# Two layers of attention and routed experts on one core: Pow between scatters, expert tiles ahead of the last routing, statistics carried with x, more buffers

## The chip, the core and the metric

The kernel runs on one core of a Trainium2 chip. Its engines each have a queue of their own: TensorE (PE, with its weight loads shown as PEld), VectorE (DVE), ScalarE (ACT), GpSimd (POOL) and SyncE (SP, which here only starts DMAs). They meet by semaphores alone. The metric is the device time of one execution in microseconds (us). The engines' order is written out by hand in the kernel; no scheduler moves anything.

## The reference

The input x has 64 sequences of 64 tokens with 128 features, so 4096 tokens. Two layers follow one another, and each has an attention part and a part with 8 experts, of which each token uses one:

```python
x = x + tanh(g_xattn[0]) * attention0(layernorm(x), ctx, ctx)   # scores * d**-0.5
x = x + tanh(g_ffn[0])   * experts0(layernorm(x))               # argmax of x @ centroids.T, F = 512, relu
x = x + tanh(g_xattn[1]) * attention1(layernorm(x), ctx, ctx)
x = x + tanh(g_ffn[1])   * experts1(layernorm(x))               # argmax of a gate, F = 512, gelu
```

`layernorm` here is `(x - mean) / sqrt(var + 1e-5)` without gains; in experts0 a second layer norm with gains and biases of the expert is applied, and the result is weighted by a sigmoid of the winning score; in experts1 it is weighted by the softmax of the winning gate.

## The kernel before

The 4096 tokens are 32 tiles of 128 tokens (`TILES`), in 8 groups of 4 tiles (`G`, `GT`). A layer has two stages.

**Attention** goes group by group (step i handles group i). PE makes the scores of group i, DVE takes the maxima (`nmx`), ACT the exponentials (`pr`), PE transposes them, ACT copies them (`prT`), PE weighs the values (L1056, `pO`), DVE adds the residual (`residual`, L769 and L774, into `ROW`). The group's routing runs one step later: `route_pick` on DVE finds each token's expert and the statistics of the new x (`pinB`, L712), PE counts ranks (`ranks`, L1076), DVE makes each token's slot (`route_slot`), POOL raises the variances to the power -1/2 (`pow_b`, L362; the "Pow"), DVE and ACT make the row's extra columns from that (`route_columns`, `columns`), and POOL scatters each tile's rows to `sorted_rows` in HBM, sorted by expert (`scatter_rows`, L373, one indirect DMA per tile). In DVE's queue `route_columns(i-1)` stands ahead of `residual(i)`, so step i ends only after `pow_b(i-1)`. In layer 1 the column C4 of batch b is made inside `route_pick` of batch b+1 (L693), and a scatter waits for it.

**Experts** (`mlp`) go over 39 tiles of 128 sorted rows (`ST`), each with one expert. SP loads a tile's rows (`load_rows`, L272, into one of `NR` buffers) and its expert's first weights (`load_stage`, L256, 323 KB, one of `NS` buffers). DVE makes `hat` (L893), PE transposes it (L1164), DVE makes `rT` (L907 or L910), PE makes the first product (L1176), ACT the activation `hT` (L549), PE the second product (L1187), DVE `yb` (L919) and `ob` (L926, one of `NO` buffers), and POOL scatters `ob` to its tokens (`scatter_out`, L403). PE's order in iteration i is: transpose of tile i+3, first product of i+2, second product of i. The first 13 tiles (`CHUNK`) hold experts whose rows are known once batch 4 (tiles 0 to 19, `EARLY`) is scattered: `load_rows(0)` waits for these 20 scatters. `load_rows(13)` waits for all 32 and for `fill_pad`. `load_rows(s)` waits for the out scatter of tile s - NR, `make_out(s)` for that of tile s - NO.

Between the layers SP waits for all out scatters and loads x2 again (`load_x`, L226); DVE makes its statistics (`stats_a`, L645 to L650), POOL the power (`pow_a`, L323), DVE the shift (L655), ACT the normalised x (`normalise`, L471), PE the transposes and scores.

In the lines below `s_x` with other endings are semaphores; `pow_b` sits between the second and third scatter of a step:

```python
for i in range(G):
    ...
    if i >= 2: scatter_rows(l, (i - 2) * GT, (i - 2) * GT + 2)
    if i >= 1: pow_b(l, i - 1)
    if i >= 2: scatter_rows(l, (i - 2) * GT + 2, (i - 1) * GT)
```

## Time and profile before

| | us |
|---|---|
| time, median of 3 runs (lowest, highest) | 321.41 (320.45, 324.69) |
| time of the profiled execution | 319.65 |
| its span in the profile | 317.9 |
| PE busy (share) | 267.4 (84%) |
| PEld busy | 234.4 (74%) |
| DVE busy | 211.1 (66%) |
| ACT busy | 189.9 (60%) |
| POOL busy | 181.7 (57%) |

In the timeline layer 0's attention runs up to about 69 us and its expert tiles up to 155 us, layer 1's attention from 159 to 226 us, and its expert tiles to the end. A row of the timeline gives start, duration, engine, line, operation, output and inputs; "[1.45 <-DVE ROW L693]" says that the engine idled 1.45 us before it and that this instruction ended the wait. SPq is SP's queue of DMA issues.

### The profile page before, as it was taken

What the parts mean: (1) busy time and instruction counts of PE and PEld (TensorE: products, weight loads), DVE (VectorE), ACT (ScalarE), POOL (GpSimd) and SP (SyncE); (2) the same over time, 40 slices, a digit from 0 to 9 for tenths busy, and PEclk for the clock granted to TensorE, in tenths of its full rate; (3) what the DMA queues carried; (4) which work ended last, traced back from release to release, by engine and by line L of the source; (5) the groups of instructions that cost most, each with busy time, mean ns of one, the idle gap of its engine ahead of it and who ended that gap; (6) DMA issues with size and microseconds to landing.
All of it is one profiled execution on the core that took longest, in us unless ns stands there. A gap on an engine that the chain in (4) does not pass through costs nothing.

```text
span 317.9 us, 8432 instructions
## 1 busy us (share of the span) xinstructions
PE 267.4 (84%) x2196; PEld 234.4 (74%) x2196; DVE 211.1 (66%) x1056; ACT 189.9 (60%) x606; POOL 181.7 (57%) x200
## 2 busy tenths in 40 slices
PE   7898779647997999999997776795289999999990
PEld 7765556347996899999975454463289999999990
DVE  4899778975744667666678986668556555556550
ACT  2956877633865787778328666663056655655650
POOL 6355888885176454445623367676734746455453
PEclk9999999956999999999999979979559999999997
DMA  7995111288578888884081001115766898888700
GB/s 201 348 423 226 41 37 40 72 239 240 144 231 225 236 258 249 236 235 132 20 235 33 0 31 45 39 40 163 208 181 178 242 276 229 270 240 240 240 29 0
DMA packets 39965, 53.64 MB, mean 169 GB/s; under 512 B 5707, under 2 KB 26321, under 8 KB 39664
## 3 DMA queue, kind: packets, MB, share of 16 engines
q1 hardware_dynamic: 35088, 43.78, 47.7%
q0 software_dynamic: 4544, 8.93, 7.8%
q10 hardware_dynamic: 288, 0.40, 0.5%
q8 instruction: 20, 0.33, 0.4%
...
## 4 chain that ended last, share of the span: by engine, by line
PE 38%; DVE 18%; POOL 14%; issue 13%; DMA 8%; SPq 4%; ACT 3%; POOLq 1%; DVEq 0%; ACTq 0%
PE bank L1176 16%; PE pO L1187 15%; POOL sorted_rows L373 8%; POOL ROW L362 5%; DMA rows<-sorted_rows 4%; DVE ROW L774 3%; DVE bnA L645 3%; PE bank L1164 2%; DVE bnB L666 2%; DMA x_rows<-ob,rows 2%; SPq L217 2%; PE pO L1111 1%; DMA out_dram<-ob,rows 1%; DVE mvA L648 1%; SPq L256 1%
## 5 line engine op out<-in xcount | busy, mean ns | idle before, releaser
L549 ACT ACTIVATE hT<-bank,stage 128x128 f32<-128x128 f32 x312 | 88.6, 367 | 34.7 <-PE bank L1176 34.7
L373 POOL DMA_INDIRECT sorted_rows<-ROW,slot x64 | 63.6, 994 | 43.6 <-issue 15.4
L1176 PE MATMUL bank<-rT,stage 128*128 128x128 f32 x624 | 87.2, 285 | 0.0
L1187 PE MATMUL pO<-W,hT 128*128 x624 | 82.0, 275 | 0.0
L1176 PEld LDWEIGHTS bank<-rT,stage 128*128 128x128 f32 x624 | 79.5, 200 | 1.3 <-DVE rT L907 0.7
L1187 PEld LDWEIGHTS pO<-W,hT 128*128 128x128 f32 x624 | 75.9, 192 | 0.0
L403 POOL DMA_INDIRECT x_rows<-ob,rows x39 | 37.9, 972 | 29.4 <-DVE ob L926 19.7
L403 POOL DMA_INDIRECT out_dram<-ob,rows x39 | 37.9, 972 | 28.8 <-DVE ob L926 17.7
L893 DVE TENSOR_SCALAR hat<-rows 128x128 f32<-128x128 f32 x78 | 27.8, 356 | 37.0 <-DMA rows<-sorted_rows 35.6
L471 ACT ACTIVATE xn<-X,nmA,rA 128x128 f32<-128x128 f32 x64 | 26.3, 483 | 12.0 <-DVE nmA L655 11.8
L1044 PEld LDWEIGHTS bank<-ident,pr 128*64 128x64 f32 x64 | 6.0, 115 | 33.8 <-ACT xg L500 33.7
L557 ACT ACTIVATE x2b<-rows 128x128 f32<-128x128 f32 x39 | 19.3, 496 | 17.7 <-DVE ob L926 17.5
L323 POOL TENSOR_TENSOR rA<-pinA,minus_half 128x4 f32<-128x4 f32 (+1 forms) x12 | 14.8, 1232 | 24.5 <-DVE pinA L650 24.5
L1164 PE MATMUL bank<-ident,hat 128*128 128x128 f32 x78 | 22.9, 294 | 6.5 <-DVE hat L893 5.5
L1044 PE MATMUL bank<-ident,pr 128*64 128x128 f32 x64 | 10.7, 293 | 20.6 <-ACT xg L500 20.6
L919 DVE TENSOR_TENSOR yb<-pO,stage 128x128 f32<-128x128 f32 x78 | 21.9, 281 | 4.4 <-PE pO L1187 4.1
L1056 PE MATMUL pO<-V,prT 128*128 128x137 f32 x128 | 22.5, 326 | 2.6 <-ACT prT L512 2.5
L362 POOL TENSOR_TENSOR ROW<-pinB,minus_half 128x8 f32<-128x8 f32 (+1 forms) x16 | 21.9, 1368 | 4.2 <-DVE pinB L712 4.0
L499 ACT ACTIVATE pr<-bank,nmx 128x64 f32<-128x64 f32 x64 | 14.8, 314 | 12.7 <-DVE nmx L859 12.7
L1056 PEld LDWEIGHTS pO<-V,prT 128*128 128x128 f32 x128 | 19.0, 220 | 3.9 <-ACT prT L512 3.6
L907 DVE TENSOR_SCALAR rT<-bank,stage 128x128 f32<-128x128 f32 x39 | 15.8, 405 | 5.4 <-PE bank L1164 5.1
L774 DVE SCALAR_TENSOR_TENSOR ROW<-pO,rden,X 128x136 f32<-128x136 f32 x64 | 18.5, 352 | 0.6
...
## 6 DMA issues: line engine op xcount, KB each, us to landing
...
sorted_rows<-ROW,slot POOLq DMA_INDIRECT x64, 2.4
```

Source lines behind the costliest of these rows:

```text
L362: pool.tensor_tensor(ROW[:, t0:t1, C0:C0 + both].rearrange("p t c -> p c t"), pinB[:, 0:both, t0:t1], minus_half[:, 0:both, 0:t1 - t0], AL ...
L373: pool.indirect_dma_start(sorted_rows[l], bass.IndirectOffsetOnAxis(ap=slot[:, tt:tt + 1], axis=0), ROW[:, tt, :], None, bounds_check=DUMM ...
L403: pool.indirect_dma_start((x2_rows, out_rows)[l], bass.IndirectOffsetOnAxis(ap=rows[s % NR][:, ID:ID + 1].bitcast(I32), axis=0), ob[s % NO ...
L471: ins = act.activation(xn[c % 2][:, j, :], X[:, tt, 0:D], ACT.Identity, bias=nmA[:, tt:tt + 1], scale=rA[:, tt:tt + 1])
L549: ins = act.activation(hT[s % 3][:, part], pH[s % 3][:, part], func, bias=stage[s % NS][:, F + c:F + c + 1])
L774: ins = dve.scalar_tensor_tensor(ROW[:, tt, 0:D + E], pO4[:, j // 2, j % 2, 0:D + E], rden[:, tt:tt + 1], X[:, tt, :], ALU.mult, ALU.add)
L893: dve.tensor_scalar(hat[s % 3][:, :], r[:, 0:D], r[:, C1:C1 + 1], r[:, C0:C0 + 1], ALU.subtract, ALU.mult).then_inc(s_hat, 1)
L919: dve.tensor_tensor(yb[s % 2][:, :], pO[:, s % 2, 0:D], stage[s % NS][:, F + FC + 2:SW], ALU.add).then_inc(s_yb, 1)
L1056: ins = pe.matmul(pO[:, j // 2, (j % 2) * VW:(j % 2 + 1) * VW], prT[g % 2][:, j, :], v, start=True, stop=True)
L1164: pe.transpose(pX[s % 2][:, 0:P], hat[s % 3][:, :], ident[:, :]).then_inc(s_rt, 1)
L1176: ins = pe.matmul(pH[s % 3][:, part], stage[s % NS][:, part], rT[s % 3][:, :], start=True, stop=True)
L1187: ins = pe.matmul(pO[:, s % 2, 0:D], hT[s % 3][:, c * P:(c + 1) * P], W2[l][:, bass.ds(experts[l][s] * F + c * P, P)], start=c == 0, stop= ...
```

## The change

- **Pow in its place.** A table `SCATTERS` says for each step i from 2 how many scatters go ahead of `pow_b(i-1)` and how many behind it: in layer 0 three ahead and none behind in every step, in layer 1 (0, 2), (2, 1), (3, 1), (3, 1), (3, 1), (3, 0). So 18 and 20 scatters have gone by the end of attention, where it was 24. `tail` sends what is left of tiles 0 to 19, then `pow_b(7)`, then the other 12.
- **Tiles begin ahead.** The routing of the last batch moves from before the expert loop into it, on DVE and on PE: `hat` of tiles 0 and 1 and `rT` of tile 0 now come ahead of `route_pick(7)`; `ranks(7)`, and in layer 0 `prep_value(1)`, come behind the first product of tile 0. `later_counts` and `later_table` move to iterations 1 and 2.
- **Statistics carried.** In layer 0 each output tile gets its statistics on DVE (`bn_stats` after `ob`, `bn_aggr` one iteration later), and the rows written to `x2_rows` have 138 columns (x2, 8 zeros, mean, variance) where they had 128. Layer 1's `stats_a` is then one small addition per group. The out scatter waits for the aggregate (`s_out`), ACT's `x2b` for the addition (`s_add`).
- **First group's normalisation** is split: ACT does two of its four tiles, DVE the other two. PE's filler matmuls (L1105) at the start of layer 1 fall from 3 to 1.
- **Buffers.** `NR` 12 to 16, `NO` 6 to 8. From tile 13 SP issues `load_rows(s)` and then `load_stage(s)`; before, `load_stage(s+1)` followed `load_rows(s)`.

```diff
-    NS, NR, NO = 8, 12, 6
+    NS, NR, NO = 8, 16, 8
+    SCATTERS = (((3, 0),) * 6, ((0, 2), (2, 1), (3, 1), (3, 1), (3, 1), (3, 0)))
...
-                for s in range(NR):
+                for s in range(CHUNK):
                     load_rows(s)
                     if s + 3 < NS:
                         load_stage(s + 3)
                 sp.wait_ge(s_toti, l + 1)
                 for e in range(E):
                     fill_pad(e)
-                    if e % 2:
+                    if e % 2 and NS + e // 2 < CHUNK:
                         load_stage(NS + e // 2)
-                load_stage(CHUNK - 1)
-                for s in range(NR, ST):
+                for s in range(NS + E // 2, CHUNK):
+                    load_stage(s)
+                for s in range(CHUNK, ST):
                     load_rows(s)
-                    if s + 1 < ST:
-                        load_stage(s + 1)
+                    load_stage(s)
...
-                    if i >= 2:
-                        scatter_rows(l, (i - 2) * GT, (i - 2) * GT + 2)
+                    first, past = SCATTERS[l][i - 2] if i >= 2 else (0, 0)
+                    scatter_rows(l, gone, gone + first)
                     if i >= 1:
                         pow_b(l, i - 1)
-                    if i >= 2:
-                        scatter_rows(l, (i - 2) * GT + 2, (i - 1) * GT)
+                    scatter_rows(l, gone + first, gone + first + past)
+                    gone += first + past
...
+            def tail(l, gone):
+                early = BATCHES[EARLY][1]
+                scatter_rows(l, gone, max(early, (NB - 3) * GT))
                 pow_b(l, NB - 1)
-                scatter_rows(l, first + 2, first + 2 * GT)
+                scatter_rows(l, max(early, (NB - 3) * GT), TILES)
...
-                for j in range(GT):
+                for j in range(GT if c else GT // 2):
...
+                if l == 1:
+                    dve.tensor_scalar(pinA[:, tiles_of(g)], X[:, tiles_of(g), XV], EPS, None, ALU.add).then_inc(s_stA, 1)
+                    return
...
-                    dve.scalar_tensor_tensor(ob[s % NO][:, :], yb[s % 2][:, :], r[:, C4:C4 + 1], residue,
-                                             ALU.mult, ALU.add).then_inc(s_out, 1)
-
-                route_pick(l, NB - 1, NB - 2 if l == 1 else None)
-                route_slot(l, NB - 1)
+                    dve.scalar_tensor_tensor(ob[s % NO][:, 0:D], yb[s % 2][:, :], r[:, C4:C4 + 1], residue,
+                                             ALU.mult, ALU.add).then_inc(s_add if l == 0 else s_out, 1)
+                    if l == 0:
+                        dve.wait_ge(s_add, s + 1)
+                        mark(dve.bn_stats(bnO[s % 2][:, :], ob[s % NO][:, 0:D]))
+                        part_of_out[s] = chain[0]
+
+                def out_stats(s):
+                    after(part_of_out[s])
+                    dve.bn_aggr(ob[s % NO][:, XM:XM + 2], bnO[s % 2][:, :]).then_inc(s_out, 1)
+
                 for i in range(-4, ST + 1):
...
+                    if l == 0 and 0 <= i - 2:
+                        out_stats(i - 2)
...
-                    if i == -4:
-                        route_columns(l, NB - 1)
-                    if i == -2:
+                    if i == -3:
+                        route_pick(l, NB - 1, NB - 2 if l == 1 else None)
+                    if i == -1:
+                        route_slot(l, NB - 1)
+                        if l == 1:
+                            route_columns(1, NB - 1)
+                    if i == 0 and l == 0:
+                        route_columns(0, NB - 1)
+                    if i == 1:
                         later_counts(l)
...
-                            fill_time(3)
+                            fill_time(1)
...
-                ranks(l, NB - 1)
-                if l == 0:
-                    prep_value(1)
...
+                    if i == -1:
+                        if l == 0:
+                            prep_value(1)
+                        ranks(l, NB - 1)
```

POOL, the last steps of layer 0's attention and its end, before (each `ROW<-pinB` is a Pow, each DMA row so many tiles' scatters; the `sorted_rows` rows are the scatters to the sorted order, `x_rows` the first outputs):

```order
L362 TENSOR_TENSOR ROW<-pinB,minus_half 128x2x4
L373 DMA sorted_rows<-ROW,slot 33920x144 x4
L362 TENSOR_TENSOR ROW<-pinB,minus_half 128x2x4
L373 DMA sorted_rows<-ROW,slot 33920x144 x4
L362 TENSOR_TENSOR ROW<-pinB,minus_half 128x2x4
L373 DMA sorted_rows<-ROW,slot 33920x144 x6
L403 DMA x_rows<-ob,rows 4096x128 x39
```

The same place after:

```order
L368 TENSOR_TENSOR ROW<-pinB,minus_half 128x2x4
L379 DMA sorted_rows<-ROW,slot 33920x144 x3
L368 TENSOR_TENSOR ROW<-pinB,minus_half 128x2x4
L379 DMA sorted_rows<-ROW,slot 33920x144 x2
L368 TENSOR_TENSOR ROW<-pinB,minus_half 128x2x4
L379 DMA sorted_rows<-ROW,slot 33920x144 x12
L413 DMA x_rows<-ob,rows 4096x138 x39
```

Between two Pows stand three scatters, not four; tiles 18 and 19 stand behind the Pow of batch 6, and twelve scatters behind that of batch 7.

DVE, between the last residual of layer 0 (`ROW<-pO`) and the first instructions of the last batch's pick (`rAi`, `bnB`, `lg`), before:

```order
L769 RECIPROCAL rden<-pO 128x4
L774 SCALAR_TENSOR_TENSOR ROW<-pO,rden,X 128x136 x4
L673 TENSOR_TENSOR rAi<-pinA,rA 128x4
L666 BN_STATS bnB<-ROW 128x6
L681 TENSOR_TENSOR lg<-xg,rAi 128x32
```

and after:

```order
L787 RECIPROCAL rden<-pO 128x4
L792 SCALAR_TENSOR_TENSOR ROW<-pO,rden,X 128x136 x4
L911 TENSOR_SCALAR hat<-rows 128x128 x2
L927 TENSOR_SCALAR rT<-bank,stage 128x128
L691 TENSOR_TENSOR rAi<-pinA,rA 128x4
L684 BN_STATS bnB<-ROW 128x6
L699 TENSOR_TENSOR lg<-xg,rAi 128x32
```

Two `hat` and one `rT`, which need loaded rows, now stand ahead of the pick.

PE at the same place, before (`bank<-oh` and `bank<-base` are the ranks, `bank<-gc,pack` is `prep_value(1)`, `bank<-ident,hat` a transpose, `bank<-rT,stage` a first product):

```order
L1076 MATMUL bank<-oh,before 128x32
L1077 MATMUL bank<-base,ones_b 128x32
L1079 MATMUL bank<-oh,ones_b 128x32
L1079 MATMUL bank<-oh,ones_b 128x24
L1079 MATMUL bank<-oh,ones_b 128x16
L1079 MATMUL bank<-oh,ones_b 128x8
L1084 MATMUL bank<-base,ones_b 128x8
L1086 MATMUL bank<-oh,ones_b 128x8 x5
L974 MATMUL bank<-gc,pack 128x8
L975 MATMUL bank<-gc,pack 128x8
L1164 MATMUL bank<-ident,hat 128x128 x2
L1176 MATMUL bank<-rT,stage 128x128 x4
```

and after:

```order
L1200 MATMUL bank<-ident,hat 128x128 x2
L1212 MATMUL bank<-rT,stage 128x128 x4
L1200 MATMUL bank<-ident,hat 128x128
L1011 MATMUL bank<-gc,pack 128x8
L1012 MATMUL bank<-gc,pack 128x8
L1115 MATMUL bank<-oh,before 128x32
L1116 MATMUL bank<-base,ones_b 128x32
```

The first product of tile 0 now goes ahead of the ranks, that of tile 1 behind them.

## Rows read from the trace of the kernel before

**Rows 1.** busy us (instructions) of PE, PEld, DVE, ACT, POOL; granted clock, DMA, GB/s
```profile
110.00:155.00 45.00, 45.00 (x402) 44.78 (x402) 28.33 (x93) 36.16 (x121) 23.96 (x25) 1.00 0.72 204
...
222.00:232.00 10.00, 2.77 (x22) 2.12 (x21) 5.67 (x38) 0.50 (x3) 7.56 (x9) 0.50 0.72 206
```

**Rows 2.** timeline of POOL, layer 0: start us, us, engine, line, operation
```profile
58.87 1.70 POOL L362 TENSOR_TENSOR ROW<-pinB,minus_half 128x8 f32<-128x8 f32 x1
...
65.64 1.70 POOL L362 TENSOR_TENSOR ROW<-pinB,minus_half 128x8 f32<-128x8 f32 x1
```

**Rows 3.** timeline of DVE, layer 0, between these two Pows
```profile
57.77 0.16 DVE L712 TENSOR_SCALAR pinB<-ROW 128x4 f32<-128x4 f32 x1
...
60.75 0.19 DVE L794 TENSOR_SCALAR taken_end<-fend 1x8 f32<-1x8 f32 x1
```

**Rows 4.** timeline, one round of layer 1; in brackets the idle time before
```profile
216.21 1.06 POOL L362 TENSOR_TENSOR ROW<-pinB,minus_half 128x4 f32<-128x4 f32 x1
...
221.21 0.97 POOL L373 DMA_INDIRECT sorted_rows<-ROW,slot  x1 [1.45 <-DVE ROW L693]
...
221.27 0.17 DVE L712 TENSOR_SCALAR pinB<-ROW 128x4 f32<-128x4 f32 x1
...
223.47 1.05 POOL L362 TENSOR_TENSOR ROW<-pinB,minus_half 128x4 f32<-128x4 f32 x1
```

**Rows 5.** timeline, layer 1, steps 1 and 2 of attention
```profile
177.58 1.21 PE L1056 MATMUL pO<-V,prT 128*128 128x137 f32 x8 [0.26 <-ACT prT L512]
...
180.93 0.17 DVE L769 RECIPROCAL rden<-pO 128x4 f32<-128x4 f32 x1
...
184.79 0.17 DVE L712 TENSOR_SCALAR pinB<-ROW 128x4 f32<-128x4 f32 x1
...
187.09 1.05 POOL L362 TENSOR_TENSOR ROW<-pinB,minus_half 128x4 f32<-128x4 f32 x1
```

**Rows 6.** timeline of POOL and of the SP queue, layer 0
```profile
62.09 0.98 POOL L373 DMA_INDIRECT sorted_rows<-ROW,slot  x1 [0.30 <-issue]
...
66.17 0.33 SPq L272 DMA_DIRECT2D rows<-sorted_rows  x1
...
67.83 0.33 SPq L272 DMA_DIRECT2D rows<-sorted_rows  x1
```

**Rows 7.** one line's view (L272) between 60 and 115 us
```profile
DMA to landing us min/median/max: 1.8/3.2/3.9
```

**Rows 8.** timeline, layer 0, the last batch's routing
```profile
69.10 0.15 DVE L673 TENSOR_TENSOR rAi<-pinA,rA 128x4 f32<-128x4 f32 x1
...
71.20 0.21 PE L1076 MATMUL bank<-oh,before 128*128 128x32 bf16 x1 [3.21 <-DVE oh L707]
...
71.97 0.57 PE L975 MATMUL bank<-gc,pack 128*128 128x8 f32 x2
```

**Rows 9.** timeline, first rT and second product of each layer, last of layer 0
```profile
74.64 0.40 DVE L907 TENSOR_SCALAR rT<-bank,stage 128x128 f32<-128x128 f32 x1
...
79.33 1.06 PE L1187 MATMUL pO<-W,hT 128*128 x8
...
151.78 2.95 PE L1187 MATMUL pO<-W,hT 128*128 x24
...
231.85 0.28 DVE L910 COPY rT<-bank 128x128 f32<-128x128 f32 x1
...
237.90 1.19 PE L1187 MATMUL pO<-W,hT 128*128 x8
```

**Rows 10.** timeline, from the landing of x2 to layer 1's first scores
```profile
162.01 0.87 DVE L645 BATCH_NORM_STATS2 bnA<-X 128x6 f32<-128x128 f32 x4 [1.05 <-DMA X<-x_rows]
...
164.85 1.65 ACT L471 ACTIVATE xn<-X,nmA,rA 128x128 f32<-128x128 f32 x4 [2.21 <-DVE nmA L655]
...
167.99 0.72 PE L1034 MATMUL bank<-K,xnT 128*64 128x72 f32 x16 [0.78 <-ACT xnT L479]
```

**Rows 11.** timeline of DVE, statistics of one tile
```profile
69.81 0.28 DVE L666 BATCH_NORM_STATS2 bnB<-ROW 128x6 f32<-128x128 f32 x1
```

More of the change, by code:

```diff
@@ L654, in shift_a @@
                 dve.wait_ge(s_powA, n(l, g))
-                dve.scalar_tensor_tensor(nmA[:, part], mvA[:, part, 0], -1.0, rA[:, part], ALU.mult, ALU.mult
+                dve.scalar_tensor_tensor(nmA[:, part], mvA[:, part, 0] if l == 0 else X[:, part, XM], -1.0, rA[:, part], ALU.mult, ALU.mult
                                          ).then_inc(s_nm, 1)
+                if g == 0:
+                    dve.wait_ge(s_nm, n(l, 0))
+                    for tt in range(GT // 2, GT):
+                        ins = dve.tensor_scalar(xn[0][:, tt, :], X[:, tt, 0:D], rA[:, tt:tt + 1], nmA[:, tt:tt + 1],
+                                                ALU.mult, ALU.add)
+                    ins.then_inc(s_xnd, 1)
             def route_pick(l, b, scored=None):
```

46 lines of the change are left out of this document (28 added, 18 removed).

## The prediction

> **What bounds the kernel now.** I read the page's busy times first, then the chain that ended last, then the timeline of each stage. No engine is busy throughout, so each stage has to be read by the wait that ends last in it.
>
> The expert tiles are bound by PE: in the middle of layer 0's it is busy for all of 45 us, and its 402 instructions are 402/17 = 23.65 tiles (1 transpose and 8 + 8 halves of products each), so a tile costs 45/23.65 = 1.90 us. DVE has 28.33 us of work there, 1.20 us per tile [rows 1]. Left alone, 39 tiles take from the first second product to the start of the last one 36 x 1.90 + 2 x 0.95 = 70.3 us, since the last two have no first product beside them. Layer 0 takes 151.78 + 2 x 0.95 - 79.33 = 74.4 us [rows 9], so 4.1 us are lost to waits.
>
> Attention in layer 0 is bound by POOL. Pow follows Pow after 65.64 - 58.87 = 6.77 us [rows 2], with four scatters in between. The variances were ready at 57.77 + 0.16 = 57.93 [rows 3], 0.94 us ahead of the Pow at 58.87 [rows 2]: POOL was still scattering.
>
> Attention in layer 1 has a round of 223.47 - 216.21 = 7.26 us, bound by a ring. A scatter idles 1.45 us for C4, which the pick makes; the Pow stands behind two such scatters and starts at 223.47, though its input is there at 221.27 + 0.17 = 221.44 [rows 4]; DVE needs that Pow before its residual, and the next pick comes after that.
>
> Between attention and the tiles of layer 0 PE idles for most of the time (in layer 1's gap it is busy 2.77 us of 10, at a granted clock of 0.50, the 1.2 GHz level [rows 1]).
>
> **The change, part by part.**
>
> *Pow, layer 0.* A scatter costs 0.98 + 0.30 idle = 1.28 us [rows 6]. With three per round POOL needs 6.77 - 1.28 = 5.49 us, and DVE's ring without the late Pow 6.77 - 0.94 = 5.83 us, which is the larger. Up to the Pow of batch 2 the same six scatters have gone by, so nothing changes. Batches 3 and 4 gain 0.94 each. Batch 5 gains nothing: DVE makes the early tile table there until 60.75 + 0.19 = 60.94 [rows 3], after the Pow's end at 60.57. I count nothing for the last round, where the weighed values come late on a slow PE. Sum: -1.9 us at the end of attention, none of which arrives as such, as follows.
>
> *Tiles ahead of the routing, layer 0.* `hat(0)` needs the rows of tile 0, which need scatter 19. Before, this started at 62.09 and the load was issued at 66.17, 4.08 us later [rows 6]. After, tiles 18 and 19 stand behind the Pow of batch 6: it starts near 65.64 - 0.94 - 1.8 = 62.9, and 1.70 + 0.18 + 1.34 us later, at 66.2, scatter 19 starts. The load goes at 70.3. A load takes 1.8 to 3.2 us [rows 7]; I take 2.0 for the first (little else is in flight), 2.7 for the second, which SP issues 67.83 - 66.17 = 1.66 us later [rows 6] behind a weight load. So `hat(1)` is at 74.6 and `rT(0)` at 75.0, where it was at 74.64 [rows 9]. DVE, whose residual would be done near 67 (an estimate from the round before, shifted), waits for all that. The pick, which ran from 69.10 to where the ranks begin at 71.20 [rows 8], with 0.15 more for `pinB`, takes about 2.3 us and runs behind it: 75.3 to 77.6. Then come `hat(2)` and its transpose (0.8), `prep_value` and ranks (71.97 + 0.57 - 71.20 = 1.3 [rows 8]) and the products of tiles 1 and 2. Before, `rT(0)` to the first second product was 79.33 - 74.64 = 4.7 us [rows 9]; take off 2.0 for the first product, which now runs beside the pick, add 0.3 + 2.3 + 0.8 + 1.3, and 0.9 since the clock will still be low: 8.3. The second product of tile 0 starts at 83.3, +4.0 us. Queued behind the waiting DVE is the Pow of batch 7 (77.6 to 79.3), and behind it twelve scatters: the last starts at 79.3 + 0.2 + 11 x 1.28 = 93.6. The rows of tile 13 can be loaded from 93.6 + 4.1 = 97.7.
>
> *Buffers.* Tile 12's first product falls due at 83.3 + 10 x 1.90 - 0.9 = 101.4; in DVE's queue `hat(13)` stands ahead of `rT(12)`, and its rows land by 97.7 + 3.2 = 100.9. So the chunks nearly touch. The row loads of tiles 12 to 15, which before waited for out scatters, don't any more. Of the 4.1 us lost before I keep 1.2 (range 0 to 4). End of layer 0's tiles: +4.0 - 4.1 + 1.2 = **+1.1 us**.
>
> *Statistics, in layer 0.* One `bn_stats` of 0.28 us [rows 11] per tile and an aggregate of no more. DVE's 1.20 us [rows 1] becomes at most 1.76, below PE's 1.90. Its cover is that slack; the price if it is gone is below. The last aggregate adds about 0.6 us ahead of the last out scatter, but POOL still had two scatters to send then; counted at nothing (0 to 0.6).
>
> *Into layer 1.* From x2's landing at 162.01 to the first scores at 167.99 are 5.98 us [rows 10]. The statistics (1.5 us from landing to `pinA`, of which 0.2 stay) and half of ACT's 1.65 us [rows 10] go, 2.1 us in all. DVE's eviction of the values, which scores also wait for, and one filler matmul keep 0.4 of it. **-1.7 us**, and +0.1 for 8% more bytes: **-1.6** (0 to -2.1).
>
> The Trainium skill says in "DMA: Bandwidth & Descriptors", "How a descriptor splits into AXI transactions", that a descriptor which doesn't start on a 256-byte boundary pays for the bytes below its start; 138 floats are 552 bytes, so most rows would take three or four transactions where 512 aligned bytes took two. By that rule the load of x2 would give back an estimated 0.3 to 1 us. No row of before shows a 552-byte load, and the sum above doesn't use it.
>
> *Layer 1, steps 1 and 2.* Two groups' statistics stood ahead of the residual at 180.93, though the weighed values were there at 177.58 + 1.21 = 178.79 [rows 5]: -2.1. The Pow of batch 1 started at 187.09 behind two scatters, though its input was ready at 184.79 + 0.17 = 184.96 [rows 5]: -2.1. With a little of step 0, -4.4 in all.
>
> *Layer 1, rounds.* Batch 2's Pow has the same four scatters and one `pow_a` ahead of it as before and keeps the -4.4. In the four rounds to batch 6 there are four scatters and a Pow without the wait for C4: 7.26 - (1.45 - 0.30) = 6.11 us. DVE's ring is 7.26 - (223.47 - 221.44) = 5.23 [rows 4], so POOL bounds it: 4 x 1.15 = -4.6. The Pow of batch 6 is at 214.5. Scatter 19 stands ahead of it here, at 213.4.
>
> *Tiles, layer 1.* First rows issued at 217.6, landed at 219.6; `hat(1)` at 222.0, `rT(0)` at 222.3, where it was at 231.85. Before, 237.90 - 231.85 = 6.05 us [rows 9] led to the second product; take off 1.9 for the product beside the pick, add 0.3 + 2.3 + 0.8 + 0.5: 8.0. So 230.3: **-7.6 us**. The twelve scatters end at 241; tile 13's rows are issued at 244.5, in time for 248.
>
> *Sum.* +1.1 - 1.6 - 7.6 = -8.1 us, to which I add 0.2 for DVE's thinner slack: 319.65 - 7.9 = 311.8 for a run like the profiled one. That run lies 1.8 us below the median of 321.41, which I compare with: **313.5 us**, 2.5% less. About 2%, 6.4 us, is what a measurement of this kernel can tell from no change.
>
> **The rivals.**
>
> 1. *The chunks don't meet.* Twelve scatters now follow the last Pow, and `hat(13)` blocks `rT(12)` and the outputs on DVE. For it: 79.3 + 14 + 4 + 3 us leaves 0.5 us of slack in layer 0, and tile 13's weights are now issued behind its rows. Against: layer 1 has some 1 us more slack. 2.5 us in layer 0 and 2 in layer 1: 318.
> 2. *DVE becomes the bound of layer 0's tiles.* Price: DVE's instructions overlap in the rows, but each new wait on its own result (`s_yb`, now `s_add`) costs a drain. At 2.0 us per tile, 38 x 0.1 = 3.8 us: 317. The Trainium skill, "VectorE: DVE Perf Modes", "The DRAIN you can't avoid", holds that a next operation starts only when the pipe is empty. By that every one of the six counts in full with its gap, about 2.1 us, and the time would be 321. The rows speak against a full drain, as durations are longer than the distances between starts.
> 3. *Slower than before.* The same mechanism further on: DVE's round of tile passes 1.90 us, and each 0.1 us is 3.8 us of time. To be 6.4 us slower it must eat the 7.9 gained too: 14.3/38 = 0.38, so 2.28 us per tile, nearly twice today's 1.20. 328.
> 4. *Layer 1's rounds don't shorten*, as PE and ACT close another ring. DVE's present ring is 5.23, against POOL's 6.11; the ring over PE and ACT has no row that shows it alone, and it lies below 7.26, today's round. If it were 7: 4 x 0.89 = +3.6 us, 317.
> 5. *The early start does what it says in layer 0 too*, with rows there when DVE asks. Then 4 us less: 309. Against it stands scatter 19 behind the Pow of batch 6.
>
> **How the numbers follow.** Forecast 0.52 (own range 311 to 316); rival 1 0.16; rival 2 0.12; rival 3 0.04; rival 4 0.06; rival 5 0.10. Rivals 1, 2 and 4 lie within 2%; the forecast's own range reaches 315.0, the edge of 2%, with about a tenth of the chance beyond it. Faster by over 2%: 0.52 x 0.92 + 0.10 = 0.58; slower by over 2% 0.04; the rest 0.38. The range is 309 to 319.5.
>
> **What would show it.** In layer 0: Pow to Pow 5.8 us; DVE idle for 5 us or more ahead of the first `hat`, released by the load of rows; first second product near 83. In layer 1: Pow to Pow 6.1 us, no scatter waiting for the pick; first second product 9 us earlier relative to x2's landing. In the tiles: DVE below 1.8 us per tile. The prediction is wrong if layer 0's tiles take over 1.9 us apiece, if tile 13's `hat` is waited for by more than 2 us, or if layer 0's first `hat` isn't late.

## The result and the profile after

The changed kernel took 311.91 us (median of 4 runs, 308.94 to 315.72) beside 321.95 us for the kernel before (4 runs). The ratio is 0.9694, with a 95% interval of 0.9646 to 0.9743, so it is 8.3 to 11.4 us faster. The run of 315.72 us was in a slow state of the chip, and this ratio, like all ratios below, goes by fast runs alone. The prediction said 313.5 us, in a range of 309.0 to 319.5. The profiled execution has a span of 308.7 us against 317.9, 9.2 us less.

The first view is the timeline of the changed kernel in layer 0, around the last batches (start us, us, engine, line, operation, tiles; idle time before it and what ended that in brackets). L368 is Pow, L379 the scatter, L911 `hat`, L1212 the first product, L1223 the second product.

```profile
51.05 1.68 POOL L368 TENSOR_TENSOR ROW<-pinB,minus_half 128x8 f32<-128x8 f32 x1 [0.43 <-DVE pinB L730]
...
56.93 1.68 POOL L368 TENSOR_TENSOR ROW<-pinB,minus_half 128x8 f32<-128x8 f32 x1 [0.44 <-DVE pinB L730]
...
60.44 2.12 SPq L260 DMA_DIRECT2D stage<-in_EX_dram  x3
...
63.84 1.68 POOL L368 TENSOR_TENSOR ROW<-pinB,minus_half 128x8 f32<-128x8 f32 x1 [1.47 <-DVE pinB L730]
...
67.05 0.97 POOL L379 DMA_INDIRECT sorted_rows<-ROW,slot  x1 [0.31 <-issue]
...
69.54 0.33 SPq L276 DMA_DIRECT2D rows<-sorted_rows  x1
...
71.41 0.35 DVE L911 TENSOR_SCALAR hat<-rows 128x128 f32<-128x128 f32 x1 [4.22 <-DMA rows<-sorted_rows]
...
73.47 0.35 DVE L911 TENSOR_SCALAR hat<-rows 128x128 f32<-128x128 f32 x1 [1.72 <-DMA rows<-sorted_rows]
...
74.19 2.07 PE L1212 MATMUL bank<-rT,stage 128*128 128x128 f32 x8
...
76.34 1.70 POOL L368 TENSOR_TENSOR ROW<-pinB,minus_half 128x8 f32<-128x8 f32 x1 [8.32 <-DVE pinB L730]
...
81.62 1.43 PE L1223 MATMUL pO<-W,hT 128*128 x8
```

Pow follows Pow after 5.88 us, where it was 6.77 [rows 2], and POOL now waits 0.44 us for the variances. DVE, idle for 4.22 and 1.72 us, waits for the rows of tiles 0 and 1, and those wait for scatter 19 at 67.05, which stands behind the Pow of 63.84. The first second product comes at 81.62 instead of 79.33 [rows 9].

Second, in the middle of layer 0's tiles, the busy times of PE, PEld, DVE, ACT and POOL with the number of instructions, then granted clock, DMA share and GB/s; with them the same for the gap ahead of layer 1's tiles:

```profile
110.00:150.00 40.00, 40.00 (x358) 39.78 (x357) 32.91 (x129) 32.70 (x108) 20.61 (x22) 1.00 0.82 239
215.00:225.00 10.00, 4.93 (x30) 4.08 (x30) 6.23 (x36) 0.26 (x2) 2.05 (x2) 0.50 0.71 187
```

PE is still busy throughout: 358/17 = 21.1 tiles in 40 us are 1.90 us each, as before [rows 1]. DVE has 32.91/21.1 = 1.56 us per tile, where it had 1.20. In the gap the clock is at 0.50, as before.

Third, the timeline from the end of layer 0's tiles to the end (L413 is the out scatter, L654 takes the carried variances, L1073 the scores):

```profile
151.48 2.96 PE L1223 MATMUL pO<-W,hT 128*128 x24
...
157.18 0.97 POOL L413 DMA_INDIRECT x_rows<-ob,rows  x1 [0.30 <-issue]
...
162.44 0.17 DVE L654 TENSOR_SCALAR pinA<-X 128x4 f32<-128x4 f32 x1 [0.91 <-DMA X<-x_rows]
...
166.41 0.72 PE L1073 MATMUL bank<-K,xnT 128*64 128x72 f32 x16 [0.78 <-ACT xnT L488]
...
181.15 1.01 POOL L368 TENSOR_TENSOR ROW<-pinB,minus_half 128x4 f32<-128x4 f32 x1 [3.17 <-DVE pinB L730]
...
188.22 1.05 POOL L368 TENSOR_TENSOR ROW<-pinB,minus_half 128x4 f32<-128x4 f32 x1
...
212.89 1.04 POOL L368 TENSOR_TENSOR ROW<-pinB,minus_half 128x4 f32<-128x4 f32 x1 [0.21 <-DVE pinB L730]
...
227.61 1.88 PE L1223 MATMUL pO<-W,hT 128*128 x8
...
238.14 0.97 POOL L379 DMA_INDIRECT sorted_rows<-ROW,slot  x1 [0.30 <-issue]
...
244.04 0.33 SPq L276 DMA_DIRECT2D rows<-sorted_rows  x1
...
246.52 0.35 DVE L911 TENSOR_SCALAR hat<-rows 128x128 f32<-128x128 f32 x1 [2.15 <-DMA rows<-sorted_rows]
```

From x2's landing to the first scores are 3.97 us, where it was 5.98 [rows 10]. The Pows of batches 1, 2 and 6 start 14.7, 21.8 and 46.5 us after those scores; before it was 19.1, 26.4 and 55.5 [rows 4, 5, 10]. The row at 246.52 is the `hat` of tile 13: DVE waited 2.15 us for rows that SP could issue only at 244.04, 5.90 us after the last of the twelve scatters started (238.14). Five more rows of the timeline of the kernel before, which the reasons below use: three weight loads, the last out scatter of layer 0, the Pow of batch 2 in layer 1, and the last scatter of layer 1 with the first load of rows behind it:

```profile
61.52 2.04 SPq L256 DMA_DIRECT2D stage<-in_EX_dram  x3
...
156.93 0.97 POOL L403 DMA_INDIRECT x_rows<-ob,rows  x1 [0.31 <-issue]
...
194.42 1.05 POOL L362 TENSOR_TENSOR ROW<-pinB,minus_half 128x4 f32<-128x4 f32 x1
...
245.44 0.97 POOL L373 DMA_INDIRECT sorted_rows<-ROW,slot  x1 [0.30 <-issue]
...
250.88 0.33 SPq L272 DMA_DIRECT2D rows<-sorted_rows  x1
```

The stages of every profiled execution, in us, worked out from such rows. The first is counted from the Pow of batch 0, since the loads at the start move that by up to 2.7 us from run to run; "tiles" is from a layer's first second product to PE's end in it.

| kernel | to layer 0's tiles | tiles 0 | to layer 1's scores | attention 1 | tiles 1 | ratio to before |
|---|---|---|---|---|---|---|
| before | 57.6 | 75.4 | 13.3 | 69.9 | 71.9 | 1 |
| changed | 59.2 | 72.8 | 12.0 | 61.2 | 73.1 | 0.9694 |
| e1_scatter19 | 57.1 | 73.9 | 12.0 | 60.6 | 74.0 | 0.9663 |
| e2_pick_early | 58.6 | 73.6 | 12.0 | 60.9 | 73.5 | 0.9734 |
| e3_both | 56.8 | 73.7 | 12.0 | 60.7 | 72.4 | 0.9613 |
| e4_pow_undone | 57.1 | 74.7 | 12.0 | 65.0 | 72.8 | 0.9758 |
| e5_tiles_undone | 57.8 | 74.7 | 12.1 | 59.2 | 73.9 | 0.9720 |
| e6_stats_undone | 59.9 | 73.3 | 14.1 | 65.3 | 73.3 | 0.9840 |
| e7_buffers_undone | 59.1 | 74.6 | 12.0 | 61.1 | 72.3 | 0.9696 |
| e8_dve_load | 58.8 | 77.5 | 14.6 | 60.5 | 73.6 | 0.9880 |
| e9_aligned | 59.6 | 73.2 | 12.0 | 60.7 | 73.3 | 0.9706 |
| b1_pow_alone | 57.2 | 77.6 | 13.3 | 62.2 | 75.5 | 0.9896 |
| v1_fills_first | 56.0 | 77.3 | 12.0 | 60.5 | 76.9 | 0.9725 |
| v2_warm | 58.0 | 76.1 | 12.0 | 62.0 | 74.8 | 0.9759 |

The intervals of the ratios are 0.005 to 0.007 to either side, 1.6 to 2.3 us. Layer 1 is the same code in changed, e1, e8 and e9, and its tiles took 73.1, 74.0, 73.6 and 73.3 us: a stage of tiles says nothing below about 1 us by itself. Attention repeats within 0.7 us there.

### The profile page after: what moved, and what is told of

Read it like the earlier page. It is cut to its first block, busy times and chain, and to the rows that moved or that the text cites. A ratio compares the mean times of both kernels' runs of the same rounds, so it can differ in the third digit from the quotient of the medians.

```text
span 308.7 us, 8451 instructions
## 1 busy us (share of the span) xinstructions
PE 265.2 (86%) x2192; PEld 234.3 (76%) x2192; DVE 216.1 (70%) x1074; ACT 188.6 (61%) x602; POOL 181.3 (59%) x208
## 4 chain that ended last, share of the span: by engine, by line
PE 55%; DVE 13%; POOL 11%; issue 10%; DMA 3%; ACT 3%; POOLq 1%; SPq 1%; DVEq 0%; ACTq 0%
PE bank L1212 22%; PE pO L1223 21%; POOL sorted_rows L379 8%; PE bank L1200 3%; PE bank L1039 2%; DVE ROW L792 2%; POOL ROW L368 2%; DMA sorted_rows<-ROW,slot 2%; DMA rows<-sorted_rows 2%; DVE bnB L684 2%; PE pO L1150 2%; PE pO L1039 1%; ACT xn L480 1%; POOL rA L327 1%; PE pO L1095 1%
## 5 line engine op out<-in xcount | busy, mean ns | idle before, releaser
L1212 PE MATMUL bank<-rT,stage 128*128 128x128 f32 x624 | 88.8, 288 | 0.0
L1223 PE MATMUL pO<-W,hT 128*128 x624 | 83.1, 278 | 0.0
L1212 PEld LDWEIGHTS bank<-rT,stage 128*128 128x128 f32 x624 | 80.7, 202 | 0.8 <-DVE rT L927 0.4
L1223 PEld LDWEIGHTS pO<-W,hT 128*128 128x128 f32 x624 | 76.9, 195 | 0.3 <-issue 0.3
L379 POOL DMA_INDIRECT sorted_rows<-ROW,slot x64 | 63.3, 989 | 20.5 <-issue 19.9
L413 POOL DMA_INDIRECT out_dram<-ob,rows x39 | 37.9, 972 | 27.0 <-DVE ob L946 18.3
L413 POOL DMA_INDIRECT x_rows<-ob,rows x39 | 37.9, 971 | 26.5 <-DVE ob L955 17.4
L911 DVE TENSOR_SCALAR hat<-rows 128x128 f32<-128x128 f32 x78 | 27.6, 354 | 25.4 <-DMA rows<-sorted_rows 24.2
L368 POOL TENSOR_TENSOR ROW<-pinB,minus_half 128x8 f32<-128x8 f32 (+1 forms) x16 | 21.8, 1360 | 30.4 <-DVE pinB L730 30.3
L480 ACT ACTIVATE xn<-X,nmA,rA 128x128 f32<-128x128 f32 x60 | 24.8, 482 | 6.8 <-DVE nmA L667 6.7
L327 POOL TENSOR_TENSOR rA<-pinA,minus_half 128x4 f32<-128x4 f32 (+1 forms) x12 | 14.7, 1227 | 17.4 <-DVE pinA L662 9.8
L1200 PEld LDWEIGHTS bank<-ident,hat 128*128 128x128 f32 x78 | 11.5, 148 | 15.6 <-issue 8.7
L1095 PE MATMUL pO<-V,prT 128*128 128x137 f32 x128 | 21.2, 312 | 2.4 <-ACT prT L521 2.2
L939 DVE TENSOR_TENSOR yb<-pO,stage 128x128 f32<-128x128 f32 x78 | 21.1, 270 | 2.8 <-PE pO L1223 2.4
L508 ACT ACTIVATE pr<-bank,nmx 128x64 f32<-128x64 f32 x64 | 14.8, 314 | 12.1 <-DVE nmx L877 12.0
L930 DVE COPY rT<-bank 128x128 f32<-128x128 f32 x39 | 11.2, 287 | 14.9 <-PE bank L1200 14.1
L1083 PE MATMUL bank<-ident,pr 128*64 128x128 f32 x64 | 9.9, 277 | 13.6 <-ACT xg L509 13.6
L1095 PEld LDWEIGHTS pO<-V,prT 128*128 128x128 f32 x128 | 17.8, 207 | 3.7 <-ACT prT L521 3.3
```

The source lines that it names most:

```text
L368: pool.tensor_tensor(ROW[:, t0:t1, C0:C0 + both].rearrange("p t c -> p c t"), pinB[:, 0:both, t0:t1], minus_half[:, 0:both, 0:t1 - t0], AL ...
L379: pool.indirect_dma_start(sorted_rows[l], bass.IndirectOffsetOnAxis(ap=slot[:, tt:tt + 1], axis=0), ROW[:, tt, :], None, bounds_check=DUMM ...
L413: pool.indirect_dma_start((x2_rows, out_rows)[l], bass.IndirectOffsetOnAxis(ap=rows[s % NR][:, ID:ID + 1].bitcast(I32), axis=0), ob[s % NO ...
L480: ins = act.activation(xn[c % 2][:, j, :], X[:, tt, 0:D], ACT.Identity, bias=nmA[:, tt:tt + 1], scale=rA[:, tt:tt + 1])
L911: dve.tensor_scalar(hat[s % 3][:, :], r[:, 0:D], r[:, C1:C1 + 1], r[:, C0:C0 + 1], ALU.subtract, ALU.mult).then_inc(s_hat, 1)
L939: dve.tensor_tensor(yb[s % 2][:, :], pO[:, s % 2, 0:D], stage[s % NS][:, F + FC + 2:SW], ALU.add).then_inc(s_yb, 1)
```

## Experiments

**e1, scatters 18 and 19 ahead of Pow.** One entry of the table, on the changed kernel:

```diff
-    SCATTERS = (((3, 0),) * 6, ...
+    SCATTERS = (((3, 0),) * 5 + ((5, 0),), ...
```

> The changed kernel with one table entry changed: in layer 0 scatters 18 and 19 go out ahead of the Pow of batch 6 instead of behind it. Theory (layer 0's first hat waits for a load that waits for scatter 19, DVE idle 4.22 and 1.72 us): scatter 19 starts at about 64.0 instead of 67.05, the first load of rows is issued near 66.4 instead of 69.54, the Pow of batch 6 slips by 1.3 us, the first second product comes at 78.7 instead of 81.62, and the whole is 2 to 3 us shorter than the changed kernel (about 309). Rival (the late Pow costs DVE what the load gains): no change against the changed kernel, 312. Rival (the gain is lost where the second chunk's rows are awaited): first second product earlier, end of layer 0 not.

Measured: 310.0 us, ratio 0.9663 [0.9602, 0.9723]. The timeline of this kernel in layer 0:

```profile
63.48 0.97 POOL L379 DMA_INDIRECT sorted_rows<-ROW,slot  x1 [0.30 <-issue]
64.45 1.71 POOL L368 TENSOR_TENSOR ROW<-pinB,minus_half 128x8 f32<-128x8 f32 x1
...
66.61 0.33 SPq L276 DMA_DIRECT2D rows<-sorted_rows  x1
...
68.47 0.35 DVE L911 TENSOR_SCALAR hat<-rows 128x128 f32<-128x128 f32 x1 [0.69 <-DMA rows<-sorted_rows]
```

The load goes 2.9 us earlier, DVE waits 0.69 us for it instead of 4.22, and the first second product comes 2.1 us earlier (57.1 instead of 59.2). The late scatter is shown as the cause of the late `hat`. Of the 2.1 us layer 0's tiles give back 1.1 (73.9 instead of 72.8); the whole moved by 0.3%, inside the intervals.

**e2 and e3, the pick in DVE's wait.**

```diff
-                    if i == -3:
+                    if i == -4:
                         route_pick(l, NB - 1, NB - 2 if l == 1 else None)
```

> The changed kernel with DVE's pick of the last batch between the first and the second hat, in both layers, instead of behind the second. Theory A (the 2.2 us of the pick stand on DVE's path to the first second product): it fits into DVE's idle time ahead of the second hat (1.72 us in layer 0, 2.38 in layer 1), the twelve scatters go 2.2 us earlier, and the time falls by 3.5 to 4 us. Theory B (PE at a granted clock of 0.50 bounds that stretch, one first product taking 2.0 us there, so that the pick lies beside it): the scatters go earlier, but the first second product comes only 0.3 to 0.8 us earlier per layer, and the time falls by about 1 us.

> Both changes together: scatters 18 and 19 ahead of the Pow of batch 6 in layer 0, and the pick between the first two hats in both layers. If the load behind scatter 19 and the low clock are two separate costs, the gains add: 3 to 4 us below the changed kernel, about 308. If the pick was only hidden because the loads were late, less than the sum: 2 us.

Measured: e2 312.45 us, 0.9734 [0.9665, 0.9803]; e3 308.07 us, 0.9613 [0.9560, 0.9667]. From the first `hat` to the first second product e2 takes 9.75 us in layer 0 and 10.11 in layer 1, the changed kernel 81.62 - 71.41 = 10.21 and 227.61 - 217.09 = 10.52: 0.4 to 0.5 us less each, as theory B has it (PE, at a clock of 0.50, takes 2.07 us for tile 0's first product while DVE picks). The whole time didn't fall. Both edits together are the fastest kernel measured, but its interval touches that of the changed kernel (0.9646 to 0.9743), so 0.8% better is likely and not shown.

**e4, e6, e7, e5: each part undone in the changed kernel.**

```diff
-    SCATTERS = (((3, 0),) * 6, ...                    # e4
+    SCATTERS = (((2, 2),) * 5 + ((0, 0),),) * 2
...
-                if l == 1:                            # e6, in stats_a
-                    dve.tensor_scalar(pinA[...], X[:, tiles_of(g), XV], EPS, ...)
-                    return
-                        mark(dve.bn_stats(bnO[s % 2][:, :], ob[s % NO][:, 0:D]))
...
-    NS, NR, NO = 8, 16, 8                             # e7
+    NS, NR, NO = 8, 13, 6
...
+                route_pick(l, NB - 1, ...)            # e5, ahead of the loop
+                route_slot(l, NB - 1)
                 for i in range(-4, ST + 1):
```

> The changed kernel without its first part: two scatters ahead of each Pow and two behind it in both layers, as before, twenty of them before the tail. Theory (the Pow behind scatters that wait for C4 sets layer 1's round): Pow to Pow in layer 1 goes back from 6.1 to about 7.2 us, five rounds, and with steps 1 and 2 layer 1's tiles start 5 to 8 us later; in layer 0 the round goes from 5.9 to about 6.8 us, but scatter 19 is no longer behind the Pow of batch 6, so layer 0's tiles start no later. Together 5 to 8 us more than the changed kernel, 317 to 320. Rival (the statistics carried had already freed layer 1's ring): 1 to 2 us more.

Measured: 313.83 us, 0.9758 [0.9706, 0.981], 2.1 us over the changed kernel; less than the 5 to 8 expected. The mechanism is there (POOL in layer 1):

```profile
206.77 1.08 POOL L368 TENSOR_TENSOR ROW<-pinB,minus_half 128x4 f32<-128x4 f32 x1
...
211.79 0.98 POOL L379 DMA_INDIRECT sorted_rows<-ROW,slot  x1 [1.45 <-DVE ROW L711]
...
214.05 1.07 POOL L368 TENSOR_TENSOR ROW<-pinB,minus_half 128x4 f32<-128x4 f32 x1
```

The round is 7.28 us with its 1.45 us wait, and attention 1 takes 65.0 instead of 61.2: 3.8 us, where 5 to 8 were expected, since only the rounds up to batch 5 are of that length (from there to the Pow of batch 6 it is 5.33 us, 214.05 to 219.38). The way to layer 0's tiles is 2.1 us shorter (57.1 against 59.2), as scatter 19 is no longer late, and layer 0's tiles are 1.9 us longer (74.7 against 72.8). The undone version loses the part's gain and most of its cost together.

> The changed kernel without the carried statistics: out rows of layer 0 are 512 bytes with no statistics behind them, DVE makes those of x in layer 1 itself. Theory (sum of the prediction): from the landing of x to the first scores 1.5 us more, the end of layer 0's last out scatter 0.5 us earlier, steps 1 and 2 of layer 1's attention 2 us longer: 3 us more than the changed kernel, about 315. Rival (the statistics were hidden in layer 1 and DVE's extra work per tile costs as much): no change or faster. If 552-byte rows cost the transfer of x, its landing comes earlier after its issue than the 2.97 us of the changed kernel.

Measured: 316.52 us, 0.984 [0.978, 0.99], 4.7 us over the changed kernel. The way to layer 1's scores is 2.1 us longer and attention 1 4.1 us longer, twice what I gave it. Layer 0's tiles are not shorter without the statistics (73.3 against 72.8). The statistics are free where they are made and were not hidden where they were made before.

> The changed kernel with 13 row buffers and 6 out buffers instead of 16 and 8. Theory (the out row of tile 6 waits again for the out scatter of tile 0, which cannot start before the twelve scatters are through): DVE waits some 2 us once per layer, of which 0 to 2.5 us in all reach the end: 312 to 314.5. Rival (row buffers matter through the whole of the tiles, since a load then waits for an out scatter three tiles back): the tiles cost 0.1 us or more apiece, 4 us in layer 0 and as much in layer 1, 320.

Measured: 310.94 us, 0.9696 [0.9634, 0.9757]: no difference. By the view of waits DVE waits for an out scatter once in layer 0's tiles (1.3 us) and twice in layer 1's (1.5 us); in the whole time that doesn't show. This undoes only part of the buffers: with 13 the rows of tile 12 are still loaded ahead of the fills of the pads, with 12, as in the kernel before, behind them. No run has the changed kernel with 12.

> The changed kernel without its second part: DVE picks and places the last batch ahead of the first hat, and PE ranks it ahead of the first transpose, in both layers, as before. Theory (the loads of the first rows, not the routing, are what the tiles wait for; DVE idles 4.22 us ahead of the first hat in layer 0): the routing hides in that wait, so layer 0 is not later, layer 1 by 0.5 to 1 us, and the time is within 1 us of the changed kernel, while the last Pow comes 4 us or more earlier. Rival (the early start of the tiles carries some of the gain): 2.3 us of pick and 1 us of ranks per layer come back, 4 to 6 us more, 316 to 318.

Measured: 311.22 us, 0.972 [0.9661, 0.9778]: no difference either, as the theory says. In layer 0 the pick and its Pow come ahead of the first `hat`, inside the wait for the rows:

```profile
69.08 0.33 SPq L276 DMA_DIRECT2D rows<-sorted_rows  x1
69.33 1.68 POOL L368 TENSOR_TENSOR ROW<-pinB,minus_half 128x8 f32<-128x8 f32 x1 [2.04 <-DVE pinB L730]
...
70.92 0.35 DVE L911 TENSOR_SCALAR hat<-rows 128x128 f32<-128x128 f32 x1 [0.81 <-DMA rows<-sorted_rows]
```

The routing is complete before the first `hat` and DVE still waits 0.81 us. The tiles even start earlier (57.8 and 59.2 instead of 59.2 and 61.2 us into their stages) and then take 1.9 and 0.8 us longer.

**b1, the first part alone on the kernel before.** The same `SCATTERS` table and `tail`, with 12 row and 6 out buffers, no carried statistics and the routing ahead of the tiles.

> The kernel before with the first part of the change alone: the new places of Pow between scatters, in both layers. Theory: layer 1's rounds fall from 7.26 to 6.1 us and its batch 1 comes 2 us earlier, so layer 1's tiles start 5 to 7 us earlier; in layer 0 the round falls to 5.9 us but scatter 19 slips behind the Pow of batch 6, and the rows of tile 0 are waited for, +1 to +2 us there. Together 4 to 5 us faster than before, ratio 0.985 to 0.988. Rival (the undoing in the changed kernel, which cost only about 2 us, gives the worth of the part): ratio 0.993.

Measured: 317.53 us, 0.9896 [0.9822, 0.997]. Attention 1 gains 7.7 us, more than expected, and tiles 0 and 1 give back 2.2 and 3.6. The timeline of layer 1's tiles:

```profile
243.71 0.34 DVE L895 TENSOR_SCALAR hat<-rows 128x128 f32<-128x128 f32 x1
...
248.67 0.33 SPq L273 DMA_DIRECT2D rows<-sorted_rows  x1
...
252.17 0.35 DVE L895 TENSOR_SCALAR hat<-rows 128x128 f32<-128x128 f32 x1 [6.48 <-DMA rows<-sorted_rows]
```

The waiting `hat` is that of tile 12. The tiles start earlier and run into rows whose load is issued 5 us after the `hat` ahead of them. It is akin to rival 1, but not the same: tile 12 belongs to the first 13 tiles, and its load stands behind the last fills only because there are 12 row buffers. The 6.48 us are so the price of the earlier start and of the 12 buffers together; in the changed kernel, where the load of tile 12 goes ahead, the wait is at tile 13 and takes 2.15 us.

**e8, DVE's room.** Two further `bn_stats` per tile of layer 0, whose results nothing reads:

```diff
+                        for k in range(2):
+                            dve.bn_stats(bnX[:, s, k, :], ob[s % NO][:, 0:D])
                         mark(dve.bn_stats(bnO[s % 2][:, :], ob[s % NO][:, 0:D]))
```

> The changed kernel with two more bn_stats of the same rows per tile of layer 0, into a place that nothing reads. DVE's round of a tile in the changed kernel is 1.90 us, with 0.20 us idle in it. Theory A (DVE has only that slack left, and an instruction costs the distance from start to start, 0.31 us): 1.70 + 0.62 = 2.32 us per tile, 0.42 x 37 = 15 us more. Theory B (its busy share counts, 1.56 us per tile, since instructions overlap): 1.56 + 0.58 = 2.14, 9 us more. Theory C (PE alone bounds): no change.

Measured: 316.7 us, 0.988 [0.9822, 0.9939], by the ratios 6 us over the changed kernel. DVE in the changed kernel:

```profile
130.04 0.41 DVE L927 TENSOR_SCALAR rT<-bank,stage 128x128 f32<-128x128 f32 x1 [0.20 <-PE bank L1200]
...
130.81 0.35 DVE L946 SCALAR_TENSOR_TENSOR ob<-yb,rows,x2b 128x128 f32<-128x128 f32 x1
131.19 0.29 DVE L950 BATCH_NORM_STATS2 bnO<-ob 128x6 f32<-128x128 f32 x1
131.41 0.33 DVE L911 TENSOR_SCALAR hat<-rows 128x128 f32<-128x128 f32 x1
```

and with the load:

```profile
131.99 0.49 DVE L952 BATCH_NORM_STATS2 bnX<-ob 128x6 f32<-128x128 f32 x2
132.40 0.28 DVE L953 BATCH_NORM_STATS2 bnO<-ob 128x6 f32<-128x128 f32 x1
132.59 0.55 DVE L912 TENSOR_SCALAR hat<-rows 128x128 f32<-128x128 f32 x1
132.83 0.40 DVE L928 TENSOR_SCALAR rT<-bank,stage 128x128 f32<-128x128 f32 x1
```

The wait for PE is gone and DVE sets the tile's time, 1.98 to 2.00 us from one `yb` to the next. None of the three theories had the size: a `bn_stats` of 0.28 us whose successor doesn't need it takes 0.20 us of DVE, not 0.28 or 0.31. Where the changed kernel catches up after a wait, its `yb` follow each other after 1.55 us; 1.55 + 2 x 0.20 = 1.95. So DVE had about 0.35 us of room per tile (1.90 - 1.55), not the 0.20 that its idle time shows. At 0.08 us over 1.90 the 38 rounds account for 3 us; layer 0's tiles took 4.7 us more and the way to layer 1's scores 2.6, and what makes up the rest stays open. In the prediction I had read the rule in the Trainium skill (VectorE: DVE Perf Modes, The DRAIN you can't avoid) as if every operation counted in full with its gap; that reading doesn't hold here, as `hat` starts at 132.59 while the `bn_stats` of 132.40 runs until 132.68. The Trainium skill says in the same place (VectorE: DVE Perf Modes, The DRAIN you can't avoid) that an operation which isn't held back starts earlier, and with that the trace agrees (0.19 us from the start of this `bn_stats` to that of `hat`).

**e9, rows of x2 1024 bytes apart.**

```diff
-    x2_rows = nc.dram_tensor("x2_rows", [TOK, XW], ...
+    x2_rows = nc.dram_tensor("x2_rows", [TOK, 256], ...   # loaded: its first 138 columns
```

> The changed kernel with the intermediate rows of x 1024 bytes apart in memory instead of 552, so that each starts at a multiple of 256 bytes; the bytes moved are the same. By the rule on descriptors that begin off a boundary (the Trainium skill, DMA: Bandwidth & Descriptors, How a descriptor splits into AXI transactions) the load of x would land an estimated 0.3 to 1 us earlier after its issue and the time would fall by as much. By the traces of before and of the changed kernel (2.9 and 2.97 us from issue to first use) there is nothing to gain: the same time within 0.5 us.

Measured: 310.86 us, 0.9706 [0.9648, 0.9763], no difference. From issue to landing the loads of X (both layers together) have a median of 5.9 us in both kernels, the shortest 3.0 here and 2.9 in the changed one. In layer 1 alone, from the issue of the first load of x2 to its first use are 3.06 us here and 2.97 in the changed kernel. By the rule in the Trainium skill (DMA: Bandwidth & Descriptors, How a descriptor splits into AXI transactions) the aligned rows should have landed earlier; the measurement decides, and 552-byte rows cost nothing that can be seen.

**v1 and v2, two attempts to go further,** both with the edits of e3.

```diff
                 for e in range(E):                    # v1 and v2
                     fill_pad(e)
-                    if e % 2 and NS + e // 2 < CHUNK:
-                        load_stage(NS + e // 2)
...
-                        keep_warm(1, l, i - 1)        # v2
+                        keep_warm(5 if i == G - 1 else 1, l, i - 1)
...
+                fill_time((7, 5)[l])                  # v2, ahead of the first transpose of rows
...
+                    if i == -3:
+                        fill_time(4)
```

> Scatters 18 and 19 ahead of the Pow of batch 6 and the early pick, and in SP's queue the eight fills of the pads ahead of the weight loads of tiles 8 to 12 instead of between them. Theory (the rows of tile 13 are waited for because SP issues everything ahead of them at 0.82 us apiece and the last fill must land): the load of tile 13's rows in layer 1 is issued 2 us or more earlier after the first second product, DVE's wait of about 2 us at the hat of tile 13 goes, and the time falls by 1 to 1.5 us against the kernel with the first two changes (ratio to the kernel before about 0.957 instead of 0.961). Rival (the weights of tiles 8 to 12, now 2 to 3 us later, are waited for instead): no change or 1 us slower.

Measured: 313.01 us, 0.9725 [0.9662, 0.9788], worse than e3 by 1.1%: the rival, and the step of the theory on the rows failed as well. The load of tile 13's rows goes at 243.77, 16.0 us after the first second product (227.75), where it was 15.6 us in e3 and 16.4 in the changed kernel. Its `hat` no longer waits only because the tiles ahead of it were held up: the weights of tile 8, behind all eight fills, come late.

```profile
235.85 1.93 SPq L281 DMA_DIRECT2D sorted_rows<-pad_rows  x3
...
238.37 4.70 SPq L260 DMA_DIRECT2D stage<-in_EX_dram  x5
...
242.46 1.13 PE L1210 MATMUL bank<-rT,stage 128*128 128x128 f32 x8 [3.35 <-issue]
```

SP's queue, at 0.8 us and more per transfer, is what both chunks depend on; this reordering moved the wait from DVE to PE.

> The same, with matmuls of no use on PE where it waits: 4 more in the last step of each attention, 7 or 5 behind the last weighing and 4 behind the first transpose of rows. Theory (the granted clock of 0.50 between attention and tiles follows from PE's idle time, and the first three first products, 2.0 us each instead of 1.06, stand on the path): clock 1.0 through the gap, first second product 2 to 3 us earlier in each layer, 4 to 6 us in all, ratio about 0.942. Rival (the products are waited for by the rows' loads and the low clock is hidden, or the clock is lowered for another reason): no more than 1 us.

Measured: 313.78 us, 0.9759 [0.9703, 0.9815]. PE in layer 0, and the granted clock from 66 to 80 us:

```profile
66.61 6.25 PE L1142 MATMUL bank<-ctxT,ident 128*128 128x512 f32 x14
72.70 0.27 PE L1199 MATMUL bank<-ident,hat 128*128 128x128 f32 x1
72.81 3.60 PE L1142 MATMUL bank<-ctxT,ident 128*128 128x512 f32 x8
76.24 0.27 PE L1199 MATMUL bank<-ident,hat 128*128 128x128 f32 x1
76.35 1.06 PE L1211 MATMUL bank<-rT,stage 128*128 128x128 f32 x8
```

```profile
66.00:80.00 14.00, 13.61 (x69) 8.28 (x69) 7.34 (x39) 3.90 (x16) 6.78 (x8) 1.00 0.66 185
```

The clock stays at 1.00 (2.4 GHz) where it was 0.51 in e3, and the first product takes 1.06 us instead of 2.07. From the second transpose to the first second product are 80.00 - 76.24 = 3.76 us, against 7.2 in e3. But each filler is two matmuls of 0.43 us, and I had counted one: they run until 76.3 and hold the transposes back, whose `hat` was ready at 69.5. The gain of the clock is shown for this stretch; the version is not an improvement, neither on e3 nor on v1, whose order in SP's queue it shares (0.9725). Half as many fillers were not tried.

## Why the prediction came out as it did

In the frame of the profiled run it said -7.9 us, and that run shows -9.2. Its Pow of batch 0 started 0.70 us later than before (22.43 against 21.73), which the change doesn't explain; counted from there it gained 9.9 us. By its own parts:

1. **What bounds each stage:** held. PE still bounds the tiles at 1.90 us, and in layer 1 the Pow behind scatters that wait was the round's cost: e4 brings the 1.45 us wait and the 7.28 us round back.
2. **Pow in layer 0:** round 5.83 said, 5.88 measured. That batch 5 gains nothing was wrong: it gained, and the stall came one batch later (1.47 us ahead of 63.84). Counted from the first Pow, batch 6 gains 2.5 us (63.84 - 22.43 against 65.64 - 21.73). The prediction isn't of one piece here: its sum says 1.9, but its Pow of batch 6 at 62.9 is 2.7 us earlier than before.
3. **The late first `hat`:** the mechanism held (5.94 us of idle time on DVE, "5 or more" said) and e1 shows it by taking it away. Mis-sized was the time from scatter 19 to the load: 4.08 us taken from [rows 6], 2.49 measured. In the kernel before three weight loads were issued just ahead of that scatter, at 61.52; in the changed one they were issued at 60.44, 6.6 us before it. The other kernels fit: in all where the weights were issued 6.6 us ahead of scatter 19 it is 2.5 to 2.8 us to the load, in e1, e3, v1 and v2, at 3.5 to 3.6 us ahead, 2.9 to 3.1, and in e4, at 0.57 us ahead as in the kernel before, 4.03. In e4 no further scatter follows on POOL, so it isn't that either. No run moved the weights alone, so that they held the scatter up is likely and not shown. With point 2 it puts the first second product at 81.62 instead of 83.3.
4. **Tiles of layer 0:** of 4.1 us lost before, 1.5 remain (81.62 to 153.4, the start of the last second product, against 70.3); 1.2 was said. End of layer 0's tiles: -0.3 us instead of +1.1, all of it from point 3; 0.7 us of later start are still in that -0.3. I had credited the buffers with the waits that went. With 13 and 6 (e7) the whole time is the same, though its tiles 0 took 1.8 us more in one profile. What the step from 12 to 13 row buffers is worth is not measured: in both kernels with 12, before and b1, the `hat` of tile 12 in layer 0 waits for its rows (1.80 and 3.29 us), in the changed kernel it doesn't. The credit is neither borne out nor refuted.
5. **Statistics in layer 0:** free, as said; 1.56 us per tile below the bound of 1.76. e6 and e8 show it from both sides.
6. **Into layer 1:** -1.6 said, -1.3 measured. From landing to scores 2.0 us went; the last tile's statistics, counted at nothing, cost 0.55 (the last out scatter starts 3.8 us after the last second product's start instead of 3.25 [rows 9], with 156.93 for the scatter before).
7. **Layer 1, steps 1 and 2:** -4.4 said, 14.74 - 19.10 = -4.4 measured. **Rounds from batch 2 to 6:** -4.6 said; (223.47 - 194.42) - (212.89 - 188.22) = 4.4 measured. Of the split of the first (2.1 each for Pow and statistics) Pow's half holds: from layer 1's first scores to the Pow of batch 1 it is 2.0 us longer in e4 and 2.1 us shorter in b1 than in before. The statistics, undone under the new order, cost 4.0 us there (188.44 - 169.73 = 18.71 in e6), so the two overlap in part.
8. **The start of layer 1's tiles:** -7.6 said, -8.7 measured from scores to second product (61.2 against 69.9).
9. **The chunks in layer 1:** wrong. "In time" was said; DVE waited 2.15 us at the `hat` of tile 13, and that tile's round took 3.36 us instead of 1.89, 1.5 us lost. The step that failed is "the twelve scatters end at 241; rows are issued at 244.5": I let 3.5 us pass from the last scatter to the load, and 244.04 - 238.14 = 5.9 passed. The term was taken from scatter 19, behind which SP's queue was nearly empty; the trace of before already had 250.88 - 245.44 = 5.4 us for the last scatter of this layer. It took that long here, since the fills of the pads and the weight loads were still in SP's queue. Layer 1's tiles gave back 1.2 us. So rival 1, priced at 2 us in this layer, happened in part, and one of the prediction's own signs of being wrong, a wait of more than 2 us at tile 13's `hat`, was met. That the time came out within 2 us of the forecast owes something to luck: this miss and the gains of points 3 and 8 cancel in part.

From -7.9 to -9.2: layer 0's tiles ended 1.4 us earlier than said and attention 1 was 1.1 us shorter; the way between was 0.3 and layer 1's tiles 1.2 us longer; the 0.2 us set aside for DVE were not needed.

The rivals: DVE as the bound of the tiles (2 and 3) was excluded by PE's busy time and by e8, which had to add 0.40 us per tile to reach 1.98. Rival 4 didn't happen (rounds of 6.1 us). Rival 5 didn't either, and e1 shows what it would have given: about 2 us at the start of layer 0's tiles, half of it lost later.

What each part is worth in the changed kernel, by undoing it: statistics 4.7 us, Pow's place 2.1, the early tiles nothing that can be measured, and the buffers beyond 13 and 6 neither. Each is known to about 2 us. They don't add up to the 10 us gained; one reason, argued from the stages, is that Pow's place pays in layer 1 only where the rows are there in time (b1: 7.7 gained, 5.8 given back by the tiles). The unmeasured step to 13 row buffers is another candidate.
